# Small products of the attention biases as VectorE dots, and a new order of the weight folds, in a four-layer graph network

## The edit

`tb` and `u` leave the list of units. VectorE computes Wk bq, Wq bk and bq·bk in layer 1 as nine multiply-and-sum instructions over rows of Wk and Wq, which are loaded a second time (1 MB each) into the place of `ya_lo` once layer 0's products are done. Wq bk goes through DRAM to become a row on all partitions. `g` is placed ahead of `wf`, so that the last unit is one of `wf`; the first turn of the links comes directly behind `BEHIND`, and one piece of `REST` follows each of the eight turns. The rows of `g` are kept in `fold2` until they are stored.

```diff
+        wk_rows = at("wk_rows", r2 + 2 * W, [P, FB, D], F32)
+        wq_rows = at("wq_rows", r2 + 3 * W, [P, FB, D], F32)
...
-        UNITS += each("m")[:2] + [("tb", 0, 0), ("u", 0, 0)] + each("m")[2:] + along[6] + along[7]
-        UNITS += [("bw", 0, 0)] + each("w12") + each("wf") + [("g", 0, 0)]
+        UNITS += each("m") + along[6] + along[7]
+        UNITS += [("bw", 0, 0)] + each("w12") + [("g", 0, 0)] + each("wf")
...
-        assert len(BEHIND) + len(REST) == len(ORDER) - 4 - ALONG and len(REST) >= 4
+        assert len(BEHIND) + len(REST) == len(ORDER) - 4 - ALONG and len(REST) == NB
...
-            sp.wait_ge(unit_out, NU)
-            sp.dma_start(fold_rows[:, :], grow[:]).then_inc(fold_kept, 16)
+            sp.wait_ge(unit_out, upto["g"])
+            sp.dma_start(fold_rows[:, :], grow).then_inc(fold_kept, 16)
...
+            for n, b in enumerate((bq, bk)):
+                sp.dma_start(bqk_rows[:, n, :], b.partition_broadcast(P)).then_inc(bqk_in, 16)
+            sp.wait_ge(hs_done, 2 * HALF)
+            sp.dma_start(wk_rows[:], wview(wk)).then_inc(wqk_in, 16)
+            sp.dma_start(wq_rows[:], wview(wq)).then_inc(wqk_in, 16)
+            sp.wait_ge(dots_set, 2 * FB + 1)
+            sp.dma_start(u_rows[0, :].rearrange("(c p) -> p c", p=P), ucol[:],
+                         allow_slow_non_contiguous=True).then_inc(u_kept, 16)
+            sp.wait_ge(u_kept, 16)
+            sp.dma_start(urow[:], u_rows[0, :].partition_broadcast(P)).then_inc(u_in, 16)
...
-                elif kind == "tb":
-
-                    pe.wait_ge(unit_out, upto["bT"])
-                    for c in range(FB):
-                        mm = pe.matmul(to[:, k:k + 1], wkt[:, c, cols], bcol[:, 0, c:c + 1],
-                                       start=c == 0, stop=c == FB - 1)
-                    if last:
-                        pe.wait_ge(bqb_set, 1)
-                        mm = pe.matmul(to[:, FB:2 * FB], ones[:], bqb[:], start=True, stop=True)
-                elif kind == "u":
-
-                    pe.wait_ge(unit_out, upto["bT"])
-                    mm = pe.matmul(to, bcol[:, 1, k:k + 1].to_broadcast([P, P]), wqt[:, k, :], start=first, stop=last)
...
-            for m in BEHIND + REST[:4]:
+            for m in BEHIND:
                 piece(m)
             for h in range(NB):
                 turn_links(h)
-                for m in REST[4 + (len(REST) - 4) * h // NB:4 + (len(REST) - 4) * (h + 1) // NB]:
+                for m in REST[h:h + 1]:
                     piece(m)
...
             for k in range(NB):
                 copy_adj(k)
-                if k % 2 == 0 and UA + 1 + k // 2 < NU - 1:
-                    copy_unit(UA + 1 + k // 2)
+                if k == HALF:
+                    copy_unit(UA + 1)
                 if 2 <= k < 2 + HALF:
                     high0(k - 2)
-            for n in range(UA + 1 + NB // 2, NU - 1):
+            for n in range(UA + 2, NU - 1):
                 copy_unit(n)
...
-            dve.wait_ge(unit_done, max(upto["xw"], upto["m"], upto["u"]))
+            dve.wait_ge(unit_done, max(upto["xw"], upto["m"]))
...
             low(2 * NB - 1, yb, xs[:, NB - 1, :], dinv[:, 1, NB - 1:NB])
 
+            dve.wait_ge(wqk_in, 32)
+            dve.wait_ge(bqk_in, 32)
+            for n, (w, to) in enumerate(((wk_rows, tb), (wq_rows, ucol))):
+                for k in range(FB):
+                    V.tensor_tensor_reduce(out=w[:, k, :], in0=w[:, k, :], in1=bqk_rows[:, n, :], scale=SCALE, scalar=0.0,
+                                           op0=ALU.mult, op1=ALU.add, accum_out=to[:, k:k + 1]).then_inc(dots_set, 1)
+            dve.wait_ge(dots_set, 2 * FB)
+            V.tensor_tensor_reduce(out=wq_rows[:, 0, :], in0=bqk_rows[:, 0, :], in1=bqk_rows[:, 1, :], scale=SCALE,
+                                   scalar=0.0, op0=ALU.mult, op1=ALU.add, accum_out=c0[:]).then_inc(dots_set, 1)
+            dve.wait_ge(dots_set, 2 * FB + 1)
             dve.wait_ge(fold_in, 32)
...
-            V.tensor_reduce(c0[:, FB:FB + 1], c0[:, 0:FB], AX.X, ALU.add)
+            dve.wait_ge(u_in, 16)
```

More of the change, by code:

```diff
@@ L150, in gnn_kernel @@
         edge_key = at("edge_key", at_keys, [P, 2, CPG * G], F32)
-        grow = at("grow", at_keys, [2, D], F32)
+        bqk_rows = at("bqk_rows", at_keys, [P, 2, D], F32)
+        u_rows = nc.dram_tensor("u_rows", [1, D], F32, kind="Internal").ap()
         fold_rows = nc.dram_tensor("fold_rows", [2, D], F32, kind="Internal").ap()
@@ L160, in gnn_kernel @@
         fold2 = sb("fold2", [P, D], F32)
+        grow = fold2[0:2, :]
         urow = sb("urow", [P, D], F32)
@@ L170, in gnn_kernel @@
         span_at = sb("span_at", [P, ROUNDS], F32)
-        bcol = sb("bcol", [P, 4, FB], F32)
-        brow = sb("brow", [4 * FB, P], F32)
-        bqb = sb("bqb", [P, FB], F32)
+        bcol = sb("bcol", [P, 2, FB], F32)
+        brow = sb("brow", [2 * FB, P], F32)
+        ucol = sb("ucol", [P, FB], F32)
         group_lim = sb("group_lim", [G, 3, SPANS], F32)
@@ L182, in gnn_kernel @@
         gcol = sb("gcol", [P, FB, 2], F32)
-        c0 = sb("c0", [P, FB + 1], F32)
+        c0 = sb("c0", [P, 1], F32)
         degs = sb("degs", [P, 2, NB], F32)
@@ L220, in gnn_kernel @@
         counted = sem("counted")
-        bqb_set = sem("bqb_set")
+        wqk_in, bqk_in = sem("wqk_in"), sem("bqk_in")
+        dots_set = sem("dots_set")
+        u_kept, u_in = sem("u_kept"), sem("u_in")
         unit_done = sem("unit_done")
@@ L277, in gnn_kernel @@
         for n, (kind, _, _) in enumerate(UNITS):
-            if kind in ("tb", "bw"):
+            if kind == "bw":
                 ORDER += [(m, k) for k in range(4) for m in (n, n + 1)]
@@ L286, in gnn_kernel @@
                         ORDER += turns[2 * k:2 * k + 2] + [(n, k)]
-            elif UNITS[n - 1][0] not in ("tb", "bw") and not any(u[0] == "xw" for u in UNITS[n + 1:n + 3]):
+            elif UNITS[n - 1][0] != "bw" and not any(u[0] == "xw" for u in UNITS[n + 1:n + 3]):
                 ORDER += [(n, k) for k in range(4)]
@@ L292, in weight_of @@
             kind = UNITS[ORDER[m][0]][0]
-            return {"T": TURNED, "b": D // 2, "w": D // 2 if kind == "bw" else FB * P * 2}.get(kind[-1], FB * P * 2)
+            return TURNED if kind[-1] == "T" else D // 2 if kind == "bw" else FB * P * 2
         def ended(m):
@@ L391, in _ @@
             sp.dma_start(wk_sb[:], wview(wk)).then_inc(w_in["k"], 16)
-            for n, b in enumerate((bq, bk, b1, b2)):
+            for n, b in enumerate((b1, b2)):
                 sp.dma_start(brow[n * FB:(n + 1) * FB, :], b.rearrange("(c p) -> c p", p=P)).then_inc(cols_in, 16)
@@ L450, in _ @@
             nc.gpsimd.memset(count[:, ZEROED:NB, :].bitcast(F32), 0.0).then_inc(const_set, 1)
-            pool.wait_ge(unit_out, upto["bT"])
-            nc.gpsimd.tensor_tensor(bqb[:], bcol[:, 0, :], bcol[:, 1, :], ALU.mult).then_inc(bqb_set, 1)
             for h in range(NB):
@@ L555, in piece @@
                         return
-                    pe.wait_ge(cols_in, 16 * 4)
-                    mm = pe.transpose(to[:, 0:4 * FB], brow[:], ident[0:4 * FB, 0:4 * FB])
+                    pe.wait_ge(cols_in, 16 * 2)
+                    mm = pe.transpose(to[:, 0:2 * FB], brow[:], ident[0:2 * FB, 0:2 * FB])
                 elif kind == "m":
@@ L560, in piece @@
                     mm = pe.matmul(to, wqt[:, k, rows], wkt[:, k, :], start=first, stop=last)
-                elif kind == "tb":
-                    pe.wait_ge(unit_out, upto["bT"])
-                    for c in range(FB):
-                        mm = pe.matmul(to[:, k:k + 1], wkt[:, c, cols], bcol[:, 0, c:c + 1],
-                                       start=c == 0, stop=c == FB - 1)
-                    if last:
-                        pe.wait_ge(bqb_set, 1)
-                        mm = pe.matmul(to[:, FB:2 * FB], ones[:], bqb[:], start=True, stop=True)
-                elif kind == "u":
-                    pe.wait_ge(unit_out, upto["bT"])
-                    mm = pe.matmul(to, bcol[:, 1, k:k + 1].to_broadcast([P, P]), wqt[:, k, :], start=first, stop=last)
                 elif kind == "g":
+                    pe.wait_ge(w_in["3"], 16)
                     pe.wait_ge(unit_out, upto["bw"])
@@ L581, in piece @@
                     for c in range(FB):
-                        mm = pe.matmul(to[:, k:k + 1], w2_sb[:, c, cols], bcol[:, 2, c:c + 1],
+                        mm = pe.matmul(to[:, k:k + 1], w2_sb[:, c, cols], bcol[:, 0, c:c + 1],
                                        start=c == 0, stop=c == FB - 1)
@@ L959, in copy_unit @@
                 if kind == "w1T" and f == 0:
-                    act.wait_ge(unit_done, max(upto["tb"], upto["u"], upto["m"]))
+                    act.wait_ge(unit_done, upto["m"])
                 if kind == "xT":
@@ L963, in copy_unit @@
                 elif kind == "bT":
-                    ins = nc.scalar.copy(bcol[:].rearrange("p n c -> p (n c)"), at_bank[:, 0:4 * FB])
```

(9 more changed lines are left out.)

## The computation

```python
edge_index = jnp.stack([src, dst])
x = layernorm(x + L0(x))     # adj = links or links.T, plus eye, scaled by degrees; adj @ (x @ weight) + bias
x = layernorm(x + L1(x))     # three convolutions in a row, W1 b1, W2 b2, W3 b3, nothing between them
x = layernorm(x + L2(x))     # q = x@Wq+bq, k = x@Wk+bk, v = x@Wv+bv; masked softmax(q @ k.T / sqrt(512)) @ v
x = layernorm(x + L3(x))     # two convolutions with relu between them
```

## Baseline

| | before |
|---|---|
| median of 3 runs | 567.65 us (567.15 to 568.31) |
| the profiled execution's own time | 567.68 us |
| its span in the profile | 565.9 us |
| TensorE busy | 554.7 us, 98% of the span |
| VectorE busy | 332.0 us, 59% |
| ScalarE busy | 169.5 us, 30% |
| granted TensorE clock | full in all 40 slices |
| chain that ended last | TensorE 90%, VectorE 5%, issue 2%, VectorE's queue 2% |

### Its profile

How to read it: one execution, slowest core, us unless ns; L and a number is a source line. 1 busy time by engine, 2 the same in 40 slices (tenths; PEclk the granted TensorE clock), 3 DMA queues, 4 the chain that set the end, 5 groups by cost and what they waited for, 6 DMA issues and landing times.

```text
span 565.9 us, 6587 instructions
## 1 busy us (share of the span) xinstructions
PE 554.7 (98%) x2179; PEld 346.5 (61%) x2179; DVE 332.0 (59%) x753; ACT 169.5 (30%) x364; POOL 128.2 (23%) x129
## 2 busy tenths in 40 slices
PE   8999999999999999999999999999999999999995
PEld 6655656445788744888865674544454686468643
DVE  7989898847687034225585984956374700540165
ACT  5998687455012222011040000321123103210200
POOL 3000000027234401203226630560410340000022
PEclk9999999999999999999999999999999999999999
DMA  8724000001000000000000000000040000000012
GB/s 291 250 76 148 2 1 1 2 0 38 1 3 1 0 1 0 0 1 0 2 3 0 1 0 0 1 1 0 1 167 0 2 0 1 0 0 1 0 57 95
DMA packets 9434, 16.24 MB, mean 29 GB/s; under 512 B 1571, under 2 KB 1843, under 8 KB 9398
## 3 DMA queue, kind: packets, MB, share of 16 engines
q1 hardware_dynamic: 9398, 15.75, 7.9%
HBM read 13.64 MB, written 2.11 MB: 28 GB/s over the span
## 4 chain that ended last, share of the span: by engine, by line
PE 90%; DVE 5%; issue 2%; DVEq 2%; ACT 0%; POOL 0%; POOLq 0%
PE bank L716 16%; PE bank L698 16%; PE bank L768 14%; PE bank L886 13%; PE bank L908 10%; PE bank L882 4%; PE bank L626 3%; PE bank L591 2%; PE bank L560 2%; PE bank L595 2%; DVE count L1229 2%; PE bank L587 2%; PE bank L898 1%; DVE hot_key L1213 1%; PE bank L603 1%
## 5 line engine op out<-in xcount | busy, mean ns | idle before, releaser
L472 POOL TENSOR_TENSOR rstd<-veps,mhalf 128x1 f32<-128x1 f32 x32 | 22.7, 710 | 207.8 <-DVE veps L1303 204.9
L908 PE MATMUL bank<-vv,probt 128*128 128x512 f32 x128 | 56.1, 592 | 0.0
L768 PE MATMUL bank<-v_sb,gt 128*128 128x512 f32 (+1 forms) x136 | 55.3, 567 | 0.0
L1229 DVE TENSOR_TENSOR count<-bank,count 128x192 f32 x128 | 45.7, 357 | 11.9 <-PE bank L626 7.9
L716 PE MATMUL bank<-adj,y_hi 128*128 128x512 f32 x128 | 51.5, 402 | 0.0
L716 PE MATMUL bank<-adj,y_lo 128*128 128x512 f32 x128 | 50.3, 393 | 0.0
L1310 DVE SCALAR_TENSOR_TENSOR xs<-bank,dinv,xs 128x512 f32<-128x512 f32 x23 | 17.0, 749 | 49.8 <-PE bank L768 37.3
L986 ACT ACTIVATE apart<-col_lo,edge_key 128x128 bf16<-128x128 int16 x128 | 44.2, 397 | 0.7 <-PE bank L615 0.7
L768 PEld LDWEIGHTS bank<-v_sb,gt 128*128 128x128 f32 x136 | 25.8, 190 | 28.8 <-issue 27.7
L908 PEld LDWEIGHTS bank<-vv,probt 128*128 128x128 f32 x128 | 23.9, 190 | 27.7 <-issue 27.7
L1213 DVE TENSOR_TENSOR hot_key<-col_key,key 128x384 bf16<-128x384 int16 x128 | 39.7, 351 | 0.1
(11 more groups left out here) (221 smaller groups left out, 1071.1 us busy)
## 6 DMA issues: line engine op xcount, KB each, us to landing
w_sb<-in_L_gnn_W_dram SPq DMA_DIRECT2D x3, 1024.0 KB, 5.6
xs<-in_x_dram SPq DMA_DIRECT2D x2, 1024.0 KB, 7.3
v_sb<-in_L_gnn_W_dram SPq DMA_DIRECT2D x2, 1024.0 KB, 6.8
out_dram<-xs SPq DMA_DIRECT2D x7, 256.0 KB, 2.0
w_sb<-in_L_gnn_weight_dram SPq DMA_DIRECT2D x4, 256.0 KB, 6.4
wq_sb<-in_L_gnn_Wq_dram SPq DMA_DIRECT2D x1, 1024.0 KB, 10.5
wk_sb<-in_L_gnn_Wk_dram SPq DMA_DIRECT2D x1, 1024.0 KB, 12.8
wv_sb<-in_L_gnn_Wv_dram SPq DMA_DIRECT2D x1, 1024.0 KB, 7.8
```

The costliest lines, as they stand in the source:

```text
L768: mm = pe.matmul(bank[:, 0 if cols is high_cols else HALF * (s % 2) + b, cols], g(k, j), w[:, k, cols], start=k == 0, stop=k == FB - 1)
L908: mm = pe.matmul(bank[:, 6 + m % 2, :], probt[:, m % 2, j, :], vv[:, j, :], start=j == 0, stop=j == NB - 1)
L1229: return V.tensor_tensor(count[:, :, bass.ds(at_dst, WIN)], bank[:, slot, n * KEYS:(n + 1) * KEYS].rearrange("p (h d) -> p h d", h=NB), co ...
```

## Forecast, written ahead of the run

It took TensorE to bound the edge phase and folds while VectorE keeps up. Terms: 7.1 + 0.6 + 0.8 - 0.7 = 7.8 us, so 567.65 - 7.8 = 559.8 us; 8 times in 10 between 558.0 and 562.3 us.

## Measured

Change in run time: -1.1%.

The changed kernel takes 561.47 us (median; 561.27 to 561.91, 4 runs) beside 567.8 us of the kernel before on the same chip: 6.3 us less, a ratio of 0.9885 with a 95% interval of 0.9864 to 0.9906.

The account below looks back on a forecast made before the run.

Parts of the forecast that it names:

- 7.1 us of small matmuls: Edge phase: four turns of eight one-column matmuls (0.81 us) and four of two wide ones (0.97 us) leave TensorE, saving 7.1 us.
- are likely to be bound by TensorE still: Edge loop: 9.00 us with usual turns stay limited by TensorE, as 7.87 us of them were busy on VectorE.
- a loop that ends about 3 us sooner: Edge loop: later pieces fill the four affected turns, so it ends about 3 us sooner; the rest is saved behind it.
- two that should go: Behind the edge loop: the wait for the copy of w12t (0.59 us) is hidden, those around sym (0.78 us) mostly vanish.
- one that should come: Before the first turn of the links: a new wait for the copy of one unit, perhaps 0.7 us.
- The dots cost nothing: Layer 1: nine VectorE dots, about 0.75 us each, 7 us in all, fit VectorE's 15.54 us idle before 200.30 us.

## Looking back

### Why the forecast was right in direction and 1.5 us too large

The forecast was 559.8 us, a gain of 7.8 us; measured were 561.47 us and 6.3 us, inside its range of 558.0 to 562.3 us. That it stayed inside is owed to the width of the range: the largest loss, VectorE's pace, was no term of its sum.

- *The main cause.* TensorE is the limit of this kernel, and 7.1 us of small matmuls left it (7.35 us with the one product of bq·bk, 0.23 us, which the forecast left out). That step held. With the dots in VectorE and the old order of the units, the kernel took 563.7 us beside 567.54 us; with the new order and the products still on TensorE, 566.47 us. TensorE's busy time fell by 6.3 us, its idle time hardly changed (11.2 and 11.3 us), and the span fell by 6.2 us.
- *The step that failed: "are likely to be bound by TensorE still", and from it a loop that ends about 3 us sooner.* It was read from VectorE's busy share (7.87 of 9.00 us), which leaves out its reads of the places that it adds to and the gaps between dependent instructions. In the last twelve turns ahead of W2 b1, TensorE needs 1.29 us a turn and VectorE 1.43 us. The kernel before ran them at TensorE's pace (15.43 us), because the four long turns with the small products stood ahead of them and let VectorE work ahead. Take those out, and VectorE sets the pace (17.14 us): the last edge products came 0.4 us sooner, not 3. With a half of VectorE's count adds left out of both kernels, the twelve turns of the changed kernel took 15.43 us too, the loop ended 3.0 us sooner by the change, and the times differed by 8.3 us, not 6.3. So VectorE's pace took 1.8 us of the gain by the traces and 2.0 us by the medians. The trace of the kernel before had a sign of it: ahead of the small products, at 37 to 47 us, TensorE waited 1.5 us for VectorE's one-hots. The forecast read the chain of waits from 60 us on only.
- *The waits behind the loop*, two that should go (0.6 and 0.8 us) and one that should come (0.7 us), were right in kind and size. The wait for the copy of W1 W2 (0.59 us of copy, 0.77 us of idle TensorE) and those for `sym` (0.8 us) are gone, and the wait for one unit's copy before the first turn of the links is there, 0.68 us. With the dots and the old order TensorE waited 1.7 us for `sym`; the new order brought 1.3 us of span on top of the dots, and 1.2 us without them.
- *A small term that was not in the sum:* the fold rows g now stand inside the loop. Their four pieces take 3.71 us there against 3.53 us in one row behind the loop before, and the edge products of the three turns behind them 0.45 us each in place of 0.34 us, together 0.5 us.
- *The dots cost nothing.* That was right, with a wrong price: 11.2 us in place of 7 us, in an idle stretch of 15.5 us. Without dots and loads the kernel took 561.9 us. The price was 4 us too low without harm only because the stretch had that room.
- *The sum with what was measured:* 7.35 us of products and 0.77 and 0.78 us of waits gone, 0.68 us of a new wait, 0.5 us of the rows g and 1.8 us of VectorE's pace, in all 5.9 us. Layer 0 begins 6.3 us sooner, counted from the loop's first edge product; where the other 0.4 us come from is not shown.

### What to carry to other kernels

Where two engines pass work to each other in a loop, work taken from the slower one pays only down to the other's need for a turn. Read that need as time from turn to turn where that engine is the one that others wait for, not from its busy share, and do not take it from a stretch where long turns had let it get ahead: look for its waits in a part of the loop without them. When work leaves the busiest engine, deal out again what is left between its waits: here that was a fifth of the gain.

### What the runs showed of the hardware

A dot of 128 x 512 (multiply and sum, both inputs in SBUF) took VectorE 1.77 us while GpSimd added a bias row to `xs`, and 0.68 us as soon as GpSimd was done, in the same row of nine. GpSimd's side of it, in its timeline of the kernel after (start, busy, what):

```profile
173.66 12.94 POOL L499 TENSOR_TENSOR xs<-xs,bias 128x512 f32<-128x512 f32 x8
```

The dots that started before its end at 186.60 us took 1.77 us, the four after it 0.68 or 0.69 us; and without the dots the same eight adds took 11.14 us in place of 12.94 us. The two engines hold each other up. The Trainium skill, page "SBUF — State Buffer", section "Who interferes with whom", says that a VectorE instruction with two SBUF inputs contends with a GpSimd instruction that reads SBUF; this trace agrees, with 1.77 us against 0.68 us. It cost no time here, since the dots had 4.50 us to spare.

A matmul with only two columns of weights (the pieces of g) took TensorE as long as one with 128: 0.592 us on the mean for 512 columns, in the kernel before and after, and 0.592 us for the products of layer 1 with W1 W2 W3, which have 128 columns of weights (L770 of the kernel after).
